# mLSTM exponent arguments as five-row TensorE products in the score banks

## The diff under test

The exponent arguments are made by TensorE. For head group i, partitions 32 i to 32 i + 4 of `A_rows` hold four rows of A and a row of -1, and those of `M_rows` hold four rows of a one-hot pattern (1 for the row's own head) and a row with M of the four heads; the product of five rows is A[t] - M[s] for four heads at once, written into score bank i before the scores. ScalarE takes exponents from the bank, and the scores then overwrite it. The broadcast `Mb`, the third part of `tk`, and the subtractions of VectorE and GpSimd go away. The mask and the handoffs of `weights` become one per bank instead of one per tile. The orders of TensorE, ScalarE and SyncE change, and constants and first loads move into the first stage, which now ends after the rows have landed.

```diff
 @@ SyncE, end of the first stage
+            def load_A(b):
+                for i in range(HPG):
+                    sp.dma_start(A_rows[DH * i:DH * i + HPG, b], Aq[32 * b + i:32 * b + NH:HPG]).then_inc(rows_loaded[b], 16)
+            def load_M(b):
+                for i in range(HPG):
+                    sp.dma_start(M_rows[DH * i + HPG:DH * i + HPG + 1, b % 2], M_dram[32 * b + i:32 * b + NH:HPG].unsqueeze(0)).then_inc(rows_loaded[b], 16)
...
+            sp.wait_ge(rows_ready, 1)
+            for i in range(HPG):
+                rows = slice(DH * i, DH * i + HPG)
+                sp.dma_start(M_rows[rows, 1], M_rows[rows, 0]).then_inc(heads_marked, 16)
+            load_cx(0)
+            load_cx(1)
             sp.wait_ge(aM_ready, 1)
             sp.dma_start(M_dram, Mq[:, :]).then_inc(M_stored, 16)
+            load_A(0)
+            sp.wait_ge(M_stored, 16)
+            load_M(0)
             sp.wait_ge(exps_ready, 1)
             sp.dma_start(W_dram, WQ[:, :]).then_inc(W_stored, 16)
-            sp.wait_ge(M_stored, 16)
+            for b in range(1, B):
+                load_A(b)
             sp.wait_ge(W_stored, 16)
+            load_WQ(0)
+            load_M(1)
+            for b in range(B):
+                sp.wait_ge(rows_loaded[b], 16 * HPG * (2 if b < 2 else 1))
             stage_end(sp, 0)
 @@ GpSimd
             def causal(t):
                 p = t % 2
-                pool.wait_ge(act_decays, t + 1)
-                pool.wait_ge(decays_made, t + 1)
-                pool.affine_select(out=Dm[:, p], in_=Dm[:, p], compare_op=ALU.is_ge, fill=0.0,
-                                   base=0, pattern=[[0, NH], [1, P]], channel_multiplier=-1).then_inc(D_ready, 1)
+                for i in range(HPG):
+                    pool.wait_ge(decays_made, HPG * t + i + 1)
+                    pool.affine_select(out=Dm[:, p, i::HPG], in_=Dm[:, p, i::HPG], compare_op=ALU.is_ge, fill=0.0,
+                                       base=0, pattern=[[0, NG], [1, P]], channel_multiplier=-1).then_inc(D_ready, 1)
             for t in range(NT):
-                some_args(t)
                 weighted_k(t)
                 values(t)
                 scaled_q(t)
                 causal(t)
 @@ ScalarE
             def decays(t):
...
+                for i in range(HPG):
+                    act.wait_ge(args_done, HPG * t + i + 1)
+                    act.activation(Dm[:, p, i::HPG], BANK[i].rearrange("p (j s) -> p j s", j=NG), ACT.Exp).then_inc(decays_made, 1)
             def spread_state(t):
...
-                if t % CPB > 0:
-                    act.wait_ge(intra_done, t + 1)
+                if n >= 1:
+                    act.wait_ge(early_done, n)
...
-            for t in range(2):
-                decays(t)
+            decays(0)
             for t in range(NT):
                 if t >= 1:
                     squares(t - 1)
-                keep_hT(t)
+                if t + 1 < NT:
+                    decays(t + 1)
                 if t % CPB < CPB - 1:
                     spread_state(t)
-                if t + 2 < NT:
-                    decays(t + 2)
+                keep_hT(t)
 @@ VectorE
-            def exponents(t):
...
             def weights(t):
                 p = t % 2
-                dve.wait_ge(qk_done, t + 1)
-                dve.wait_ge(D_ready, t + 1)
                 if t >= 2:
                     dve.wait_ge(intra_done, t - 1)
                 for i in range(HPG):
+                    dve.wait_ge(qk_done, HPG * t + i + 1)
+                    dve.wait_ge(D_ready, HPG * t + i + 1)
                     dve.scalar_tensor_tensor(out=Cm[:, p, i::HPG, :], in0=BANK[i].rearrange("p (j s) -> p j s", j=NG), scalar=QSCALE,
                                              in1=Dm[:, p, i::HPG, :], op0=ALU.mult, op1=ALU.mult).then_inc(C_ready, 1)
 @@ TensorE
+            def args_of(t):
+                b, c, p = place(t)
+                cs = slice(c * P, (c + 1) * P)
+                if c == 0:
+                    pe.wait_ge(rows_loaded[b], 32 * HPG)
+                for i in range(HPG):
+                    rows = slice(DH * i, DH * i + HPG + 1)
+                    if t >= 1:
+                        pe.wait_ge(C_ready, HPG * (t - 1) + i + 1)
+                    pe.matmul(BANK[i].rearrange("p (j s) -> p j s", j=NG), A_rows[rows, b, cs], M_rows[rows, b % 2, :, cs], start=True, stop=True).then_inc(args_done, 1)
             def scores_of(t):
                 b, c, p = place(t)
-                if t >= 1:
-                    pe.wait_ge(C_ready, HPG * t)
                 for j in range(NG):
                     for i in range(HPG):
                         rows = slice(DH * i, DH * (i + 1))
+                        if j == 0:
+                            pe.wait_ge(decays_made, HPG * t + i + 1)
                         ins = pe.matmul(BANK[i][:, j * P:(j + 1) * P], ctxTb[rows, b, j, c * P:(c + 1) * P], qT[rows, t, j], start=True, stop=True)
-                ins.then_inc(qk_done, 1)
+                        if j == NG - 1:
+                            ins.then_inc(qk_done, 1)
...
+            pe.wait_ge(heads_marked, 16 * HPG)
+            args_of(0)
             scores_of(0)
+            state_of(0)
             for t in range(NT):
-                if t % CPB < CPB - 1:
-                    state_of(t)
-                if t % CPB > 0:
-                    earlier(t)
-                if t >= 1:
-                    turn_heads(t - 1)
+                if t + 1 < NT:
+                    args_of(t + 1)
+                within(t)
                 if t + 1 < NT:
                     scores_of(t + 1)
-                within(t)
-            turn_heads(NT - 1)
+                    if (t + 1) % CPB < CPB - 1:
+                        state_of(t + 1)
+                    if (t + 1) % CPB > 0:
+                        earlier(t + 1)
+                turn_heads(t)
```

More of the change, by code:

```diff
@@ L37 @@
 NEG = -1e30
-DH_END, PH_END = 9, 12
 NE, TOPK, FI = 16, 4, 192
@@ L153, in build @@
         ctxTb = a1("ctxTb", [P, B, KC, S])
-        tk = a1("tk", [P, 3, CPB, P])
+        tk = a1("tk", [P, 2, CPB, P])
         decP = a1("decP", [P, CPB, B, NG])
@@ L176, in build @@
         a1b = Arena(nc, a1.at)
-        Mb = a1b("Mb", [P, 2, NH, 2 * P])
-        WQb = a1b("WQb", [P, NG, S])
-        cx = a1b("cx", [P, 2, E])
         w = a1b("w", [P, 2, NH, DH])
@@ L185, in build @@
         Sc = a1b("Sc", [P, NG, DH])
-        St = a1b("St", [P, NG, HPG, DH])
         sq = a1b("sq", [P, NH, DH])
         hTs = a1b("hTs", [P, NG, P])
-        turn = a1b("turn", [P, HPG, V1])
         den = a1b("den", [P, NT, NH])
@@ L192, in build @@
         rec = a1b("rec", [P, NT, NH])
+        a1c = Arena(nc, max(a1a.at, a1b.at))
+        A_rows = a1c("A_rows", [P, B, S])
+        M_rows = a1c("M_rows", [P, 2, NG, S])
+        WQb = a1c("WQb", [P, NG, S])
+        cx = a1c("cx", [P, 2, E])
+        St = a1c("St", [P, NG, HPG, DH])
+        turn = a1c("turn", [P, HPG, V1])
         a2 = Arena(nc, keep.at)
@@ L302, in build @@
         cx_loaded = [sem(f"cx_loaded{p}") for p in range(2)]
-        Mb_loaded = [sem(f"Mb_loaded{p}") for p in range(2)]
+        rows_ready, heads_marked = sem("rows_ready"), sem("heads_marked")
+        rows_loaded = [sem(f"rows_loaded{b}") for b in range(B)]
         WQ_loaded = sem("WQ_loaded")
         qk_done, intra_done, st_done = sem("qk_done"), sem("intra_done"), sem("st_done")
-        dve_args, pool_args, act_decays, decays_made, D_ready = [sem(n) for n in ("dve_args", "pool_args", "act_decays", "decays_made", "D_ready")]
+        args_done, decays_made, D_ready, early_done = [sem(n) for n in ("args_done", "decays_made", "D_ready", "early_done")]
         w_ready, kw_ready, qs_ready, C_ready = [sem(n) for n in ("w_ready", "kw_ready", "qs_ready", "C_ready")]
@@ new lines, in load_cx, with load_WQ @@
+            def load_cx(t):
+                b, c, p = place(t)
+                sp.dma_start(cx[:, p], ctx[b, c * P:(c + 1) * P, :]).then_inc(cx_loaded[p], 16)
+            def load_WQ(b):
+                for i in range(HPG):
+                    sp.dma_start(WQb[DH * i:DH * (i + 1)], W_dram[b * 32 + i:b * 32 + NH:HPG, :].unsqueeze(0).to_broadcast([DH, NG, S])).then_inc(WQ_loaded, 16)
+            sp.wait_ge(rows_ready, 1)
+            for i in range(HPG):
+                rows = slice(DH * i, DH * i + HPG)
+                sp.dma_start(M_rows[rows, 1], M_rows[rows, 0]).then_inc(heads_marked, 16)
@@ L481, in _ @@
+            load_M(1)
+            for b in range(B):
+                sp.wait_ge(rows_loaded[b], 16 * HPG * (2 if b < 2 else 1))
             stage_end(sp, 0)
-            for t in range(NT):
+            for t in range(2, NT):
                 b, c, p = place(t)
[L486 to L496, removed]
-                if c == 0:
[L498 to L501, removed]
@@ L502, in _ @@
+                sp.wait_ge(w_ready, t - 1)
+                sp.wait_ge(kw_ready, states(t - 2) + 1 if (t - 2) % CPB < CPB - 1 else states(t - 2))
```

(63 more changed lines are left out.)

## The computation

```python
x = x + mlstm(layernorm(x), ctx, ctx, Wi, bi, Wf, bf, ln_scale)

def mlstm(q, k, v, ...):
    ig, fg = gates(concat(q, k, v))
    F = cumsum(log_sigmoid(fg))
    log_D = where(tril, F[s] - F[t] + ig[t], -inf)     # s: query, t: key
    D = exp(log_D - max(log_D, -1))
    C = (q @ k.T) / sqrt(32) * D
    n = maximum(abs(C.sum(-1)), exp(-max_log_D))
    h = (C / (n + eps)) @ v
    return headwise_norm(h) * ln_scale
```

## The kernel as it stood

| | before |
|---|---|
| median of 3 runs | 1430.86 us (1428.67 to 1434.84) |
| the profiled execution | 1428.84 us, span 1427.1 us |
| mean granted clock of TensorE, share of full | 0.932 |
| busy in the span: TensorE, VectorE, ScalarE, GpSimd | 87%, 56%, 47%, 58% |
| 100 to 150 us of the span: the same four busy | 35.0, 45.8, 33.7, 46.9 us of 50 |
| granted clock in 100 to 150 us, 150 to 200 us | 0.86, 0.91 |

### One profiled run, no edit

One profiled execution on the slowest core, in us unless ns is written; L12 is line 12 of the kernel. 1 busy time (PEld: TensorE's weight loads), 2 busy tenths in 40 slices (PEclk: granted clock), 3 DMA queues, 4 the chain that ended last, 5 costly groups with the idle time before them and its releaser, 6 DMA issues. The chain is left out here.

```text
span 1427.1 us, 21678 instructions
## 1 busy us (share of the span) xinstructions
PE 1234.8 (87%) x7384; PEld 1028.4 (72%) x7384; DVE 794.2 (56%) x1238; ACT 666.2 (47%) x1089; POOL 820.6 (58%) x470
## 2 busy tenths in 40 slices
PE   5356727888899999999982899999999999999999
PEld 2246627766688888888772688787878787878887
DVE  5369897396344444444446548653774578552223
ACT  1456621435566676766652443534343343632331
POOL 0179924324576666766644179636874578635562
PEclk9769875699999999999996999999999999999999
DMA  7188620320699999999996144216531354123321
GB/s 248 47 243 248 188 76 1 118 73 17 200 295 293 292 289 286 299 291 278 264 310 191 59 133 160 76 47 205 171 116 53 129 187 157 59 74 118 99 93 45
DMA packets 100867, 232.92 MB, mean 163 GB/s; under 512 B 14400, under 2 KB 30784, under 8 KB 100800
## 3 DMA queue, kind: packets, MB, share of 16 engines
q1 hardware_dynamic: 88160, 190.59, 41.7%
q0 software_dynamic: 12640, 41.43, 10.1%
HBM read 198.42 MB, written 33.55 MB: 163 GB/s over the span
## 5 line engine op out<-in xcount | busy, mean ns | idle before, releaser
L709 POOL TENSOR_TENSOR gu_lo<-gu_raw,gu_hi 128x1536 fp32r<-128x1536 f32 x49 | 171.1, 3493 | 135.3 <-ACT gu_hi L906 135.3
L762 POOL TENSOR_TENSOR wgu_lo<-wgu_raw,wgu_hi 128x2048 fp32r<-128x2048 f32 x31 | 143.8, 4638 | 143.0 <-ACT wgu_hi L994 142.9
L1603 PE MATMUL pB<-gu_hi,x_hi 128*128 128x384 f32 x440 | 161.0, 366 | 4.2 <-DVE x_lo L1341 4.2
L1605 PE MATMUL pB<-gu_hi,x_lo 128*128 128x384 f32 x440 | 151.0, 343 | 0.0
L1341 DVE TENSOR_TENSOR x_lo<-pA,x_hi 128x512 fp32r<-128x512 f32 x110 | 75.8, 690 | 135.2 <-ACT x_hi L918 135.1
L1604 PE MATMUL pB<-gu_lo,x_hi 128*128 128x384 f32 x440 | 150.9, 343 | 0.0
L1512 DVE TENSOR_TENSOR fsg<-fsg,pB 128x512 f32<-128x512 f32 x64 | 42.6, 682 | 173.6 <-ACT fsg L1048 173.6
L1433 DVE SCALAR_TENSOR_TENSOR X<-G,ck,X 128x512 f32<-128x512 f32 x56 | 114.2, 2040 | 37.2 <-DMA G<-Ys,slot 35.7
L772 POOL TENSOR_TENSOR fh_lo<-fsg,fh_hi 128x512 fp32r<-128x512 f32 x64 | 84.6, 1344 | 74.9 <-ACT fh_hi L1053 74.6
L1603 PE MATMUL pA<-r_hi,wgu_hi 128*128 128x512 f32 x256 | 101.2, 395 | 8.1 <-DVE fsg L1512 5.1
L1048 ACT ACTIVATE fsg<-pA 128x512 f32<-128x512 f32 x64 | 38.0, 597 | 148.6 <-PE pB L1605 148.1
(11 more groups left out here) (345 smaller groups left out, 3310.4 us busy)
## 6 DMA issues: line engine op xcount, KB each, us to landing
gu_raw<-gate_upT SPq DMA_DIRECT2D x49, 768.0 KB, 4.9
Ys<-yo SPq DMA_DIRECT2D x94, 256.0 KB, 4.5
Mb<-M_dram SPq DMA_DIRECT2D x8, 2048.0 KB, 12.0
wgu_raw<-w_gateT SPq DMA_DIRECT2D x32, 512.0 KB, 3.6
wgu_raw<-w_upT SPq DMA_DIRECT2D x32, 512.0 KB, 4.5
wdn_raw<-w_downT SPq DMA_DIRECT2D x32, 512.0 KB, 3.7
dn_raw<-downT SPq DMA_DIRECT2D x98, 128.0 KB, 4.9
dn_raw<-downT SPq DMA_DIRECT2D x49, 192.0 KB, 4.9
```

The source lines that it names most:

```text
L709: pool.tensor_tensor(gu_lo[:, p], gu_raw[:, p], gu_hi[:, p].bitcast(F32), ALU.subtract).then_inc(gw_lo, 1)
L762: pool.tensor_tensor(wgu_lo[:, p], wgu_raw[:, p], wgu_hi[:, p].bitcast(F32), ALU.subtract).then_inc(wgu_lo_made, 1)
L1603: pe.matmul(out_, ah, bh, start=c == 0, stop=False)
L1605: ins = pe.matmul(out_, al, bh, start=False, stop=c == n - 1)
```

## A guess before measuring

The loop was taken as bound by a TensorE-ScalarE ring, about 104 us, no gain; the first weighting comes 4 us early through the fill, so 1430.9 minus 4 gives about 1427 us, range 1418 to 1437.

## Timing with the edit

The kernel needs nearly the same time, 0.48% more.

| | before | after |
|---|---|---|
| median, 20 runs each | 1432.34 us (1426.81 to 1442.37) | 1441.07 us (1431.89 to 1448.19) |
| ratio after to before | | 1.0048, 95% interval 1.0027 to 1.0069 |
| the profiled execution | 1428.84 us, span 1427.1 us | 1434.63 us, span 1432.9 us |
| first stage ends (first instruction behind it) | 66.26 us | 77.78 us |
| first and last score weighting start | 83.39 and 187.21 us | 83.93 and 193.37 us |

The account below looks back on a forecast made before the run.

Parts of the forecast that it names:

- the expected gain of 4 us: Fill ahead of the mLSTM loop: first score weighting at 79 us, 4 us early, with no gain in the loop.
- The stage would end near 73 us: Before the loop: about 29 SyncE loads and stores, about 0.4 us each, end the stage near 73 instead of 66.
- From there to the first weighting 6 us: Between stage end and loop: arguments, exponents, scores and mask add about 6 us, first weighting at 79 us.
- The loop would be paced by a ring of TensorE and ScalarE, 7.0 us a tile: mLSTM loop: arguments 1.1, exponents 2.0, spread 1.25, copy 0.60, state product and turn 2.0 us, summing to 7.0 a tile.
- a forecast of 5.8: mLSTM loop, a batch's last tile: state spread and state product fall away, leaving about 5.8 us.
- Low clock brings 101 to about 104 us: mLSTM loop: twelve and three tiles make 101 us; some low clock on the ring brings it to about 104.
- The strongest way to slower that was named: Loop at low clock: state product and turn 3.4 us, arguments doubled, four or five tiles add 10 us; slower: 0.16.
- The rest only shifts: Behind the mLSTM loop: the change acts on about 130 of 1430 us; what follows only shifts.

## Review

### Why the prediction was wrong

The forecast was 1427 us, 4 us faster, with a range up to 1437; the kernel took 1441.07 us, 0.48% slower than before (0.27 to 0.69%).

**Main cause.** The change takes 11 us out of the start of the mLSTM loop and gives all of it back in the same place: the stage ahead of the loop now ends only when thirty small loads and stores have been issued and the last has landed. It ended at 77.8 us instead of 66.3, and the first score weighting started at 83.9 instead of 83.4. With nothing gained there, what remains is a loop that took 109.4 us instead of 103.8, and these 5.6 us are nearly all of the 5.8 by which the traced execution was slower. Against the forecast, the start was 4.9 us late and the loop 5.4 us long. With twenty of those loads issued behind the end of the stage, and the computation unchanged, the stage ended at 66.5 us, the first weighting started at 71.8, and the kernel took 1426.82 us, 0.5% faster than before (0.3 to 0.8%). With eight of them moved it came to 1.0008 of the time before (0.9978 to 1.0037).

- *The stage would end near 73 us.* This is the step that failed first, and the mis-sized term is the price of an issue. The forecast saw the queue of about 29 issues behind M, but priced them at 0.4 us each, the row of one large load from DRAM. That is 11.6 us, up to 68.1 us; for the 5 us from there to 73 it showed no row. The thirty issues took 17.6 us, 0.59 us on average and 0.62 for the rows copied within SBUF, and the last, issued behind 1 MB of another broadcast, took 3.5 us more to land. The stage ended 4.8 us later than forecast, and the expected gain of 4 us was gone.
- *From there to the first weighting 6 us.* It took 6.1.
- *The loop would be paced by a ring of TensorE and ScalarE, 7.0 us a tile.* The mechanism was right and the size short: 7.30 us, because the ring was summed from durations and the handoffs between engines were left out. That is 4 us over the loop. At a batch's end 5.90 us against a forecast of 5.8 is luck: the forecast let both the state spread (1.25 us) and the state product (0.96 us) fall away, which leaves 4.8, but took off the spread alone; the traced step, 112.00 to 117.90 us, is another chain, arguments 1.21 us, exponents 2.07, scores behind the last exponent 1.14, update of the state 0.38 and turn 1.10. With the state spread moved from ScalarE to GpSimd the steps fell to 6.80 us and the time to 0.9994 of before, so the ring did set the pace. But by 0.5 us only: 6.80 us is the chain of arguments, exponents, scores and products in TensorE's own order.
- *Low clock brings 101 to about 104 us.* It brought 105.3 to 109.4 in the profiled execution. Over four executions of this loop, unchanged in work, the time went from 106.6 us at a granted clock of 0.95 to 112.7 us at 0.88. The loop before took 103.8 us at 0.86, since GpSimd, busy 97 of those us, set its pace and TensorE's slower products fitted into its waits (71 us busy): the second step of a batch took 7.11 us at a clock of 0.75 and 7.13 us at full clock, and only in the first batch, at 0.65, 8.51 us. By putting TensorE into the chain that paces the loop, the change made the loop pay for its stretches at 1.2 GHz. The strongest way to slower that was named, four or five tiles at low clock for 10 us, is this one; in the traced execution five steps lost 4.1 us, 1 us more than the forecast had in its 104, and it came on top of the fill.
- *The rest only shifts.* From the reciprocal behind the loop to the end it took 1230.3 us, before 1231.0: right for this pair.

The profiled executions differ by 5.8 us, the ratio makes 6.9 and the medians differ by 8.7. The traces explain the 5.8; the rest is inside the interval of the ratio, and where it lies was not traced. It can be low clock in the loop, but also the stretch behind it: with the code there unchanged, the five variants of the kernel after took 1233.6 to 1237.1 us for it, all longer than the 1230.3 of the kernel after and the 1231.0 of before, each from one trace. Why the clock falls in some of the steps stays open: keeping TensorE busy for 11.4 us ahead of the loop raised it for the first arguments only, and the time was 1.0049 of before (1.0023 to 1.0074).

The five-row products themselves did what they should. Four of them, in four row groups, took 1.13 us together, while one full-height product of the same 512 columns took 0.88 us (thirteen in 11.43 us). The Trainium skill, "TensorEngine Tiling (Array Packing)", section Theoretical Speedup, gives up to four times where a dimension is at most 32. The trace agrees: here that dimension is the contraction, five rows, and the gain is 3.1 times (4 x 0.88 / 1.13).

### What to carry to other kernels

Price a move of loads to an earlier place by the issue rows of the same kind of transfer, and ask what waits for the last of them: a barrier that waits for all turns loads that are needed later into a wait for everybody. Here the stage ended at 77.8 us; the WQ loads it waited for were first used at 85.3 us and the second batch's rows at 112.0 us. The Trainium skill, "Trainium Kernel Development and Optimization", section Key Constraints, says that issuing DMAs from several engines at once saves only the sequencer's issue time. Here issue time was most of the cost, 17.6 of the 21.3 us between the store of M and the end of the stage; a second issuing engine was not tried. When work moves from the engine that paces a loop to another, write the new ring down with its handoffs, and look for the limit just below it and for what, like the clock, the old pace had hidden.

### What the runs showed of the hardware

- A copy of four 2 KB rows within SBUF took 0.62 us of SyncE's issue time (twelve in 7.45 us), more than the 0.37 us of a load of 2 MB from DRAM: here the issue cost does not follow the bytes.
- With 11.4 us of dense products ahead of the loop, TensorE's granted clock was 0.98 from 65 to 78 us; after waits of 1.42 and 0.72 us for other engines it was 0.50 from 79.2 to 92.0 us. An instruction of the arguments took 0.70 us at 78.0 us and 1.22 us at 85.2 us.
- An exponent of 128x512 read from PSUM took 0.60 us on ScalarE, as long as a copy of that size; four in a row started 0.49 us apart.
